# Moving the wait for the output weights to the first output projection, and identity matmuls on TensorE until the first weights land

## The chip, the cores and the metric

The kernel runs on one Trainium2 chip, on eight cores at once; each core does the same program on its own two of the sixteen sequences. The metric is the device time in microseconds (us) of the slowest core. TensorE (PE) multiplies matrices, with its weight loads shown apart (PEld); VectorE is DVE, ScalarE is ACT, GpSimd is POOL, and SyncE (SP) issues nearly all DMAs. ps, or banks, is the matmul output memory of eight banks; the arena is one large on-chip buffer from which every tile is cut.

## The reference

Two layers of a decoder, each with self attention or a selective scan, cross attention and a feed-forward part, and a layer norm after every residual addition. Only the first part is touched:

```python
def _L0_attn_ref(X, Wq, Wk, Wv, Wo):
    q = (X @ Wq).reshape(b, t, 16, 64).transpose(0, 2, 1, 3)
    k = (X @ Wk).reshape(b, t, 8, 64).transpose(0, 2, 1, 3)
    v = (X @ Wv).reshape(b, t, 8, 64).transpose(0, 2, 1, 3)
    q = q * cos + _rotate_half(q) * sin
    k = k * cos + _rotate_half(k) * sin
    ...
    att = 50.0 * jnp.tanh(jnp.einsum('bhqd,bhkd->bhqk', q, k) / 16.0 / 50.0)
    att = jax.nn.softmax(jnp.where(causal, att, -inf), axis=-1)
    y = jnp.einsum('bhqk,bhkd->bhqd', att, v)
    return y.transpose(0, 2, 1, 3).reshape(b, t, 1024) @ Wo
x = _layernorm(x + _L0_attn_ref(x, ...), axis=-1)
x = _layernorm(x + _L0_xattn_ref(x, ctx_1024, ...), axis=-1)
...
```

X of one core is two sequences of 128 tokens by 512. All matrices are float32.

## The kernel before

The program is written by hand for each engine: every engine has its own list of instructions in a fixed order, and they meet only in semaphores. Five stages follow each other: self attention (a), cross attention (b), experts (c), selective scan (d), normed attention with the last feed-forward (e). Work of the next stage is started inside the last part of the one before.

SP issues the loads of the start in one order, in `load_start`: the identity, x of sequence 0, the query weights in three pieces (0.5 MB for chunks 0 and 1 of the first half, 0.5 MB for chunks 2 and 3, 1 MB for the second half), small tables, the key weights (1 MB), the value weights (1 MB), x of sequence 1, the output weights Wo (2 MB), and after them the context and the weights of stage b. After these SP waits until all eight projections of stage a are done, and issues the first panels of stage c.

In stage a TensorE does, in this order, for sequence 0: `turn_x`, four transposes of x (line 112); `proj`, the projections to four banks of 512 columns, two for queries, one for keys, one for values, each from four chunks (line 231). Then, before the loop, it waits for Wo (line 324). In the loop body come `turn_x` of sequence 1, `turn_qk` of sequence 0 (twelve transposes, line 112, which wait for the rotated queries and keys that DVE and POOL make), `proj` 0 and 1 of sequence 1, `scores` (line 250), `proj` 2 and 3, and `mix_and_project`: `mix` (line 274), `turn_y` (line 112) and `out_proj` (line 296), which is the first to read Wo. A `proj` matmul of 512 columns stands in the trace as two records, a transpose as one, any other float32 matmul of 128 columns as two.

The banks that this part writes: x is turned into bank 4, projections go to banks 5 and 6, and `turn_qk` writes banks 0 to 2.

Of the kernel before, what the change touches and what calls it, by code (L numbers as in the profile page):

```python
# [17 lines left out]
P = 128  # L18
# [4 lines left out]
DMA = 16  # L23
# [30 lines left out]
def reused(eng, sem, value):  # L54

    if not isinstance(value, int) or value > 0:
        eng.wait_ge(sem, value)
# [51 lines left out]
def turn(pe, bank, tiles, ident):  # L109

    for i, tile in enumerate(tiles):
        last = pe.transpose(bank[:, i * P:(i + 1) * P], tile, ident)  # L112
    return last


def halves(tile, n=KC):

    return [tile[:, i * P:(i + 1) * P] for i in range(n)]
# [41 lines left out]
def stage_self_attention(sem, ps, arena, const, weights, x_loaded, src, dst):  # L160
# [4 lines left out]
    ident, minus_half = const["ident"], const["minus_half"]  # L165
    cos, sgnsin, causal = const["rope_cos"], const["rope_sgnsin"], const["causal"]
    Wqkv, Wo, q_loaded, kv_loaded, out_loaded, work = weights
# [45 lines left out]
    def tensor(pe, follower):  # L213
        def turn_x(b):
            pe.wait_ge(x_loaded[b], DMA)

            reused(pe, y_normed, (b - 1) * 4)
            turn(pe, ps[:, X_BANK, :], halves(src[b]), ident).then_inc(x_turned, 1)

        def proj(b, c, chunks=range(KC)):  # L220
            if c == 0:
                pe.wait_ge(xT_copied, b + 1)

                reused(pe, yT_copied, (b - 1) * 2)

            if c == 2:
                pe.wait_ge(rope_parts, b * 3 + 1)
            if c == 3:
                pe.wait_ge(rope_parts, b * 3 + 2)
            for k in chunks:  # L230
                last = pe.matmul(ps[:, P_BANK[c], :], xT[:, k, :], Wqkv[:, k, c * D:(c + 1) * D],  # L231
                                 start=(k == 0), stop=(k == KC - 1))
            if k == KC - 1:
                last.then_inc(projected, 1)
# [55 lines left out]
        def out_proj(b, chunks):  # L290
            pe.wait_ge(yT_copied, b * 2 + chunks[0] // 4 + 1)
            if chunks[0] == 0:

                pe.wait_ge(y_normed, b * 4 + 3)
            for k in chunks:
                last = pe.matmul(ps[:, O_BANK, :], yT[:, k, :], Wo[:, k, :], start=(k == 0), stop=(k == 7))
            return last

        def mix_and_project(b, last=False):

            for g in range(3):
                mix(b, g, last)
            turn_y(b, 0, last)
            mix(b, 3, last)
            out_proj(b, (0, 1))
            turn_y(b, 1, last)
            out_proj(b, (2, 3))
            out_proj(b, (4, 5, 6, 7)).then_inc(out_projected, 1)


        pe.wait_ge(const["ident_loaded"], DMA)
        turn_x(0)

        pe.wait_ge(q_loaded[0], DMA)
        proj(0, 0, (0, 1))
# [5 lines left out]
        proj(0, 2)  # L321
        pe.wait_ge(kv_loaded[1], DMA)
        proj(0, 3)
        pe.wait_ge(out_loaded, DMA)

        def body(b):
            turn_x(b + 1)
# [158 lines left out]
    def gpsimd(pool, follower):  # L486
# [25 lines left out]
        for g in (0, 2):  # L512
            mask(LAST, g)
        follower.start["gpsimd"](pool)
        norm_gpsimd(pool, LAST, norm, moments, rstd, minus_half)

    return Stage(None, tensor, scalar, vector, gpsimd, norm.out,
                 dict(projected=projected, out_projected=out_projected))

# [2325 lines left out]
```

## Time and profile before

| | |
|---|---|
| time, median of 3 runs | 545.64 us (545.62 to 566.42) |
| time of the profiled execution | 545.78 us |
| its span on the slowest core (core 4) | 543.7 us |
| spans of the eight cores | 530.5 to 543.7 us |
| PE busy on core 4 | 498.1 us (92%) |
| DVE busy | 351.9 us (65%) |
| ACT busy | 249.1 us (46%) |
| POOL busy | 140.1 us (26%) |

The span runs from the first to the last instruction of a core. Busy time is the sum over an engine's records, and the idle time before a group is put down to what released the engine last. The granted clock is that of TensorE, 1.00 at 2.4 GHz and 0.50 at 1.2 GHz; before the first change that was recorded on a core it is printed as 1.00 whatever it was, so for the first microseconds the distance between matmuls is the better witness.

### The profile page before, as it was taken

The numbers are of one execution on the slowest core, as the hardware profiler recorded it, in microseconds if no ns is written. First come the engines' busy times: TensorE is split into PE (matmuls) and PEld (weight loads), VectorE is DVE, ScalarE is ACT, GpSimd is POOL, SyncE is SP. The second block draws the span as 40 slices with busy tenths as digits, with TensorE's granted clock in tenths as the row PEclk, the third lists the DMA queues.
The fourth block names the chain that finished last, engine by engine and source line by source line (L and its number), as shares of the span: only waits on it lengthen the run. The fifth ranks groups of instructions, "written<-read, shape, count | busy, mean of one in ns | idle before, by whom it ended". The sixth has DMA issues, their size and how long they took to land.

```text
span 543.7 us, 6753 instructions; the slowest of 8 cores (530.5 to 543.7 us)
## 1 busy us (share of the span) xinstructions
PE 498.1 (92%) x2340; PEld 313.1 (58%) x2340; DVE 351.9 (65%) x600; ACT 249.1 (46%) x860; POOL 140.1 (26%) x89
## 2 busy tenths in 40 slices
PE   3879999999999999999899979799998998999994
PEld 1346565874653334444389958576776744665751
DVE  0503157418444999999773999799999674442733
ACT  0113424414314656660258757766877612641600
POOL 0204042201000000000100636355657037274401
PEclk9989999769989999999999989799998998999999
DMA  7992704000000899930035203106000405300001
GB/s 187 297 306 65 249 1 159 4 1 0 1 1 7 251 329 232 350 157 0 19 137 200 113 1 113 44 0 232 2 1 2 154 1 187 143 0 0 1 2 38
DMA packets 20328, 54.20 MB, mean 100 GB/s; under 512 B 5083, under 2 KB 6843, under 8 KB 16707
## 3 DMA queue, kind: packets, MB, share of 16 engines
q1 hardware_dynamic: 20294, 53.76, 29.5%
q8 instruction: 19, 0.31, 0.2%
q14 instruction: 15, 0.12, 0.1%
HBM read 53.18 MB, written 0.58 MB: 99 GB/s over the span
## 4 chain that ended last, share of the span: by engine, by line
PE 51%; DVE 19%; issue 11%; DMA 8%; SPq 6%; POOL 3%; ACT 1%; POOLq 1%; DVEq 0%
PE banks L105 14%; PE banks L1122 7%; PE banks L1584 6%; DVE arena L1859 6%; SPq L2675 4%; PE banks L2153 4%; PE banks L112 4%; DMA arena<-in_L_attn_Wo 3%; DVE arena L1867 3%; DMA arena<-in_L_ffn_expert_w 3%; PE banks L231 3%; DVE arena L1819 2%; PE banks L1595 1%; PE banks L2111 1%; PE banks L2131 1%
## 5 line engine op out<-in xcount | busy, mean ns | idle before, releaser
L105 PE MATMUL banks<-arena 128*128 128x512 f32 (+1 forms) x528 | 156.2, 451 | 13.1 <-issue 3.9
L105 PEld LDWEIGHTS banks<-arena 128*128 128x128 f32 x528 | 81.0, 194 | 78.5 <-issue 75.3
L1970 POOL TENSOR_TENSOR arena<-arena 128x2048 f32<-128x2048 f32 x15 | 68.1, 4541 | 71.1 <-DVE arena L1867 49.0
L1719 ACT ACTIVATE banks<-arena 128x127 f32<-128x127 f32 x256 | 75.8, 355 | 8.1 <-DVE arena L1859 8.1
L1859 DVE TENSOR_TENSOR_SCAN arena<-banks,arena 128x512 f32<-128x512 f32 x64 | 73.8, 1205 | 8.2 <-ACT banks L1719 8.2
L1584 PE MATMUL banks<-arena 128*128 128x128 f32 x512 | 63.1, 283 | 2.6 <-DVE arena L1867 2.6
L1584 PEld LDWEIGHTS banks<-arena 128*128 128x128 f32 x512 | 61.4, 199 | 4.1 <-DVE arena L1867 3.1
L157 POOL TENSOR_TENSOR arena<-arena 128x1 f32<-128x1 f32 x12 | 6.6, 551 | 215.8 <-DVE arena L139 215.8
L1122 PE MATMUL banks<-arena 128*128 128x512 f32 x128 | 59.1, 604 | 0.7 <-ACT arena L1164 0.7
L112 PE MATMUL banks<-arena 128*128 128x128 f32 x292 | 45.3, 298 | 12.0 <-DMA arena<-in_x 5.2
L112 PEld LDWEIGHTS banks<-arena 128*128 128x128 f32 x292 | 37.2, 157 | 24.5 <-issue 13.6
L1214 ACT ACTIVATE arena<-arena 128x128 f32<-128x128 f32 x112 | 32.9, 295 | 17.3 <-DVE arena L1298 10.4
L1122 PEld LDWEIGHTS banks<-arena 128*128 128x128 f32 x128 | 23.1, 190 | 26.9 <-issue 25.7
L1867 DVE TENSOR_TENSOR arena<-arena 128x2048 f32<-128x2048 f32 x15 | 34.6, 2309 | 0.0
L231 PE MATMUL banks<-arena 128*128 128x512 f32 x64 | 30.2, 627 | 4.3 <-DMA arena<-in_L_attn_Wq 3.3
L2153 PE MATMUL banks<-arena 128*128 128x512 f32 x64 | 28.1, 592 | 0.0
L231 PEld LDWEIGHTS banks<-arena 128*128 128x128 f32 x64 | 12.6, 202 | 20.4 <-issue 14.3
L1214 ACT ACTIVATION_READ_ACCUMULATOR arena<-arena 128x1 f32 x112 | 20.9, 187 | 0.0
L713 PEld LDWEIGHTS banks<-arena 128*128 128x128 f32 x128 | 19.8, 237 | 1.4 <-ACT arena L820 1.4
L713 PE MATMUL banks<-arena 128*128 128x17 f32 x128 | 19.6, 291 | 0.9 <-ACT arena L820 0.9
L2153 PEld LDWEIGHTS banks<-arena 128*128 128x128 f32 x64 | 11.9, 190 | 13.4 <-issue 13.4
L820 ACT ACTIVATE arena<-banks 128x512 f32<-128x512 f32 x16 | 9.5, 594 | 21.9 <-PE banks L112 21.9
(201 smaller groups left out, 673.9 us busy)
## 6 DMA issues: line engine op xcount, KB each, us to landing
arena<-in_L_ffn_router_w SPq DMA_DIRECT2D x8, 1024.0 KB, 7.9
arena<-in_L_ffn_expert_w SPq DMA_DIRECT2D x8, 1024.0 KB, 16.6
arena<-in_L_xattn_Wq SPq DMA_DIRECT2D x5, 1024.0 KB, 7.4
arena<-b_and_c SPq DMA_DIRECT2D x4, 1024.0 KB, 5.9
arena<-in_L_xattn_Wo SPq DMA_DIRECT2D x16, 256.0 KB, 5.6
arena<-in_L_attn_Wo SPq DMA_DIRECT2D x1, 2048.0 KB, 16.6
arena<-in_L_attn_W_in SPq DMA_DIRECT2D x1, 2048.0 KB, 12.9
arena<-in_L_attn_W_skip SPq DMA_DIRECT2D x1, 2048.0 KB, 18.6
```

What stands on the lines that cost most here:

```text
L105: last = pe.matmul(bank, stationary(c), moving(c), start=(c == 0), stop=(c == chunks - 1))
L112: last = pe.transpose(bank[:, i * P:(i + 1) * P], tile, ident)
L231: last = pe.matmul(ps[:, P_BANK[c], :], xT[:, k, :], Wqkv[:, k, c * D:(c + 1) * D], start=(k == 0), stop=(k == KC - 1))
L713: done = pe.matmul(ps[:, Y_BANK[half], h * 17:(h + 1) * 17], probT[:, n % 4, g * P:(g + 1) * P], V[:, 16 * half + h, :], start=True, stop= ...
L1122: pe.matmul(bank, xT[b][:, k, :], panel(2 * p + half)[:, k, :], start=(k == 0), stop=False)
L1214: last = act.activation(tile[n % 2][:, e, :], tile[n % 2][:, e, :], ACT.Copy, accum_out=part[b][:, e, 2 * p + kind:2 * p + kind + 1])
L1584: last = pe.matmul(ps[:, Y_BANK[i % 2], 0:TOK], ident, state[i % STATES][:, n, :], start=False, stop=(n == N - 1))
L1719: last = act.activation(ring(q)[:, n, 1:], dl[g][:, u, 1:], ACT.Exp, scale=A[:, u, k:k + 1])
L1859: dve.tensor_tensor_scan(flat, ring(q).rearrange("p n t -> p (n t)"), flat, 0.0, ALU.mult, ALU.add).then_inc(scanned, 1)
L1867: dve.tensor_tensor(state[i % STATES], state[i % STATES], Cb[g], ALU.mult).then_inc(weighed, 1)
L1970: pool.tensor_tensor(state[i % STATES], spread(dx[:, u, :], 1, N), Bb[g], ALU.mult).then_inc(inputs_ready, 1)
L2153: last = pe.matmul(ps[:, O_BANK, :], yT[:, h, :], Wo[h], start=(h == 0), stop=(h == H - 1))
```

## The change

Two edits, both in the instruction list of TensorE in stage a. The wait for the output weights leaves its place between the projections of sequence 0 and the loop, and stands in `out_proj`, ahead of the first chunk. And a helper `keep_clock` issues matmuls of the identity with itself into bank 0, six before the transposes of x of sequence 0 and sixteen after them; nothing reads what they write, and `turn_qk` writes over it later.

```diff
         def out_proj(b, chunks):
             pe.wait_ge(yT_copied, b * 2 + chunks[0] // 4 + 1)
             if chunks[0] == 0:
-
+                pe.wait_ge(out_loaded, DMA)
                 pe.wait_ge(y_normed, b * 4 + 3)
             for k in chunks:
                 last = pe.matmul(ps[:, O_BANK, :], yT[:, k, :], Wo[:, k, :], start=(k == 0), stop=(k == 7))
             return last
+
+        def keep_clock(pe, n):
+
+            for _ in range(n):
+                pe.matmul(ps[:, 0, 0:P], ident, ident, start=True, stop=True)
...
         pe.wait_ge(const["ident_loaded"], DMA)
+        keep_clock(pe, 6)
         turn_x(0)
+        keep_clock(pe, 16)
 
         pe.wait_ge(q_loaded[0], DMA)
         proj(0, 0, (0, 1))
...
         pe.wait_ge(kv_loaded[1], DMA)
         proj(0, 3)
-        pe.wait_ge(out_loaded, DMA)
 
         def body(b):
             turn_x(b + 1)
```

The first place is the start of TensorE's list, where line 302 is the matmul of `keep_clock`, line 112 a transpose, and line 231 a projection; the difference between before (-) and the change (+), with the semaphores waited for in brackets:

```order
-L112 MATMUL banks<-arena 128x128 [waits x0_loaded,ident_loaded]
-L112 MATMUL banks<-arena 128x128 x3
...
+L302 MATMUL banks<-arena 128x128 [waits ident_loaded]
+L302 MATMUL banks<-arena 128x128 x5
+L112 MATMUL banks<-arena 128x128 [waits x0_loaded]
+L112 MATMUL banks<-arena 128x128 x3
+L302 MATMUL banks<-arena 128x128 x16
 L231 MATMUL banks<-arena 128x512 [waits a_xT_copied,a_q0_loaded]
```

The identity's arrival now releases six matmuls, and only the transposes behind them wait for x; sixteen more stand ahead of the first projection.

The second place is the end of the projections of sequence 0, the turn of x of sequence 1 and the turn of queries and keys:

```order
 L231 MATMUL banks<-arena 128x512 [waits a_rope_parts,a_kv1_loaded]
 L231 MATMUL banks<-arena 128x512 x3
-L112 MATMUL banks<-arena 128x128 [waits x1_loaded,a_out_weight_loaded]
+L112 MATMUL banks<-arena 128x128 [waits x1_loaded]
 L112 MATMUL banks<-arena 128x128 x3
 L112 MATMUL banks<-arena 128x128 [waits a_roped]
```

The transposes of x of sequence 1 wait for that x alone; the next wait on this engine is for the rotated queries and keys (a_roped).

The third place is the first output projection, line 296:

```order
-L296 MATMUL banks<-arena 128x512 [waits a_y_normed,a_yT_copied]
+L296 MATMUL banks<-arena 128x512 [waits a_y_normed,a_out_weight_loaded,a_yT_copied]
 L296 MATMUL banks<-arena 128x512
```

It is here that the output weights are now waited for.

## Rows read from the trace of the kernel before

**Rows 1.** All cores: span in us and mean granted TensorE clock.

```profile
core 0: 542.8 us, clock 0.964
core 1: 532.0 us, clock 0.982
...
core 4: 543.7 us, clock 0.961
```

**Rows 2.** Chain of work that ended last, core 4: start, duration, what.

```profile
13.58 16.60 DMA arena<-in_L_attn_Wo
...
321.04 3.57 PE banks L1584 x32
```

**Rows 3.** TensorE in order of time, core 4: start, duration, what [idle before <-releaser].

```profile
5.20 1.09 PE L112 MATMUL banks<-arena 128*128 128x128 f32 x4 [5.20 <-DMA arena<-in_x]
9.56 8.89 PE L231 MATMUL banks<-arena 128*128 128x512 f32 x16 [3.28 <-DMA arena<-in_L_attn_Wq]
19.52 7.13 PE L231 MATMUL banks<-arena 128*128 128x512 f32 x16 [1.06 <-DMA arena<-in_L_attn_Wk]
30.23 3.60 PE L112 MATMUL banks<-arena 128*128 128x128 f32 x16 [3.57 <-DMA arena<-in_L_attn_Wo]
33.66 7.03 PE L231 MATMUL banks<-arena 128*128 128x512 f32 x16
40.62 2.00 PE L250 MATMUL banks<-arena 64*128 64x256 f32 x16
...
53.62 1.98 PE L296 MATMUL banks<-arena 128*128 128x512 f32 x4
...
61.03 1.69 PE L112 MATMUL banks<-arena 128*128 128x128 f32 x14
```

**Rows 4.** Stretches of core 4: busy us (records) by engine, PEclk, DMA share, GB/s.

```profile
9.56:13.14 3.58, 3.58 (x4) 1.52 (x5) 0.00 (x0) 0.00 (x0) 0.00 (x0) 1.00 1.02 350
13.14:18.45 5.31, 5.31 (x13) 2.10 (x11) 3.94 (x13) 0.21 (x1) 1.26 (x1) 1.00 0.91 253
26.65:30.23 3.58, 0.01 (x2) 0.01 (x1) 0.00 (x0) 0.60 (x1) 0.00 (x0) 1.00 1.04 328
30.23:33.66 3.43, 3.43 (x16) 3.43 (x17) 0.00 (x0) 1.77 (x3) 0.00 (x0) 0.51 0.98 308
33.66:40.62 6.96, 6.96 (x18) 2.86 (x16) 1.29 (x2) 0.62 (x2) 1.26 (x1) 1.00 0.91 304
```

**Rows 5.** Loads of the start on core 4: issues (first and last start), time to landing.

```profile
L2632 SPq DMA_DIRECT2D arena<-in_ident x1: 373/373/373, 0.7 to 0.7; - x1
DMA to landing us min/median/max: 1.9/1.9/1.9
L2636 SPq DMA_DIRECT2D arena<-in_L_attn_Wq x3: 426/469/470, 1.6 to 2.6; - x3
DMA to landing us min/median/max: 7.9/8.8/11.2
L2645 SPq DMA_DIRECT2D arena<-in_x x1: 2982/2982/2982, 10.6 to 10.6; - x1
DMA to landing us min/median/max: 3.9/8.4/12.9
```

**Rows 6.** Time order, core 4, POOL; then waits of SP: total, times, longest.

```profile
24.63 1.26 POOL L492 TENSOR_TENSOR arena<-arena 128x512 f32<-128x512 f32 x1 [2.50 <-DVE arena L428]
...
SPq L2627 <- PE banks L231: 11.5, 1, 11.5
```

**Rows 7.** TensorE in order of time, core 0, columns as in rows 3.

```profile
29.52 3.67 PE L112 MATMUL banks<-arena 128*128 128x128 f32 x16 [3.03 <-DMA arena<-in_L_attn_Wo]
...
41.24 2.00 PE L250 MATMUL banks<-arena 64*128 64x256 f32 x16
```

**Rows 8.** Stretches of core 4, then core 1, columns as in rows 4.

```profile
101.00:119.00 18.00, 17.44 (x77) 14.99 (x75) 1.47 (x5) 3.81 (x8) 1.26 (x1) 0.53 0.00 1
...
100.00:119.00 19.00, 18.44 (x144) 14.17 (x143) 6.02 (x14) 7.23 (x14) 2.88 (x3) 0.91 0.00 1
```

## The prediction

> **What bounds the kernel now.** I read the spans of the cores first: core 4 is the slowest with 543.7 us, core 1 needs 532.0, and the mean clock falls with the span, 0.961 against 0.982 [rows 1]. The profiled execution took 545.78 us, 2.1 us more than that span and 0.14 us more than the median of 545.64, so I work out a difference against it and take it off the median. TensorE is busy for 92% of the span, so what counts is where it stands still on the chain that ends last, and at which clock it runs. The chain of waits begins with a long piece, from the issue of Wo at 13.58 us to its landing 16.60 us later, at 30.2 [rows 2]. TensorE in order of time shows what it does there: it is idle for 3.57 us between the last projection of sequence 0, which ends at 26.65, and the transposes at 30.23, released by Wo [rows 3]. The first work that reads Wo is the output projection at 53.62 [rows 3], 23 us after it landed. The stretches show the second cost: just behind that idle time the clock is 0.51, and 16 transposes take 3.43 us [rows 4]. At 2.4 GHz 14 of them take 1.69 us [rows 3], 0.12 each.
>
> Ahead of that there are three more waits of TensorE: 5.20 us for x, 3.28 us for the first query weights, 1.06 us for the key weights [rows 3]. In the projections of the queries four records take 3.58 us and the next twelve 5.31 us [rows 4], 0.90 and 0.44 us each, a ratio of two: the engine began at 1.2 GHz and rose to 2.4 at 13.1 us, although the clock column prints 1.00 for both stretches, having no change to go by.
>
> **The moved wait.** On core 4 TensorE is ready at 26.65. What else do the transposes need? x of sequence 1 was issued at 10.6 and took at most 12.9 us, so it lies there at 23.5 [rows 5]. Rotated queries and keys are done when POOL's third sum ends, at 24.63 + 1.26 = 25.9 [rows 6]; `turn_qk` would ask for them at 26.65 + 4 x 0.12 = 27.1, so 1.2 us to spare. The idle time of 3.57 us goes whole, then. Since TensorE no longer stands still there, I take the clock to stay at 2.4 GHz: 16 transposes at 0.12 take 1.9 us in place of 3.43, so 1.5 us more. The eight projections of sequence 1 take 6.96 us at clock 1.00 [rows 4]; at the 0.43 to 0.44 of their kind nothing is left there, 0.1 us at most. Sum: 3.57 + 1.5 + 0.1 = **5.2 us**. Scores, at 40.62 before, should start at 35.4.
>
> The wait itself costs nothing in its new place, 53.62 - 5.2 = 48.4 against a landing at 30.2. Wo's load is issued by SP, in the same order, and nothing of this moves. SP's next act, the first panels of stage c, waits 11.5 us for the eighth projection [rows 6]; it will come 5.2 us earlier and still wait some 6 us, and with it the panels start earlier by the same amount. Everything behind is released by TensorE or by what follows it, so I carry the 5.2 us to the end.
>
> How much this differs by core: core 0 shows idle time of 3.03 us, then 3.67 us for the transposes, and scores at 41.24 [rows 7]. The stretch from its end of work, 29.52 - 3.03 = 26.49, to its scores is 14.75 us, where 1.9 + 6.9 = 8.8 us of work stands; it would gain 5.9. So a core gains 5.2 to 5.9, and I take the 5.2 of the core that ends last.
>
> **The identity matmuls.** No row has one; the nearest is the float32 matmul of 128 by 128, 32 records in 3.57 us, 16 matmuls, 0.22 us each at 2.4 GHz [rows 2], so 0.45 at 1.2 GHz. The identity lands at 0.7 + 1.9 = 2.6 [rows 5]. Six at 0.45 end at 5.3, beside a wait for x that ended at 5.20 [rows 3]: transposes and copy are late by 0.1 us, and 2 us of slack stand behind them before the query weights arrive at 9.56. Sixteen more begin at about 6.4. With a rise after 3.6 us of work, as at 9.56 to 13.1 [rows 4], the clock is up at 6.4 and they end at 10.0; if it takes twice as long they end at about 11.7; never up, 16 x 0.45 takes them to 13.6. I take 10 to 11.7. So they run past the arrival of the first query weights at 9.56 by 0.4 to 2 us, but the 16 records of the two query projections then take 16 x 0.43 = 6.9 us in place of 8.89 [rows 3]: they end at 17 to 18.6 in place of 18.45. The second half of the query weights, issued at 2.6 and 11.2 us under way, is there at 13.8 [rows 5], and is asked for at 13.4 to 15.
>
> What do up to 1.5 us bring? Nothing on core 4: the key weights land at 19.52 and TensorE was already waiting for them, for 1.06 us [rows 3]. It will wait for 1 to 2.5 us instead. Bounds from the rows: a gain of 0 where the keys land last, 0.5 us where a core worked without a gap, and a loss of 1 us if the clock stays down until 13.6 (20.5 against 19.52). I take 0.
>
> Here a rule can be weighed. The rows say that the time won before the key weights is given back in waiting for them. The Trainium skill, page "TensorE: Matmul & The Clock Gate", Part 1, says that the throttled clock is the default and that activity releases it; by that alone the earlier activity would pay off in full, which is rival F. The trace agrees with the mechanism (0.90 against 0.44 us), but not with its being worth anything on core 4.
>
> **Rivals.**
>
> *A, the clock falls while TensorE waits for the key weights.* For it: on core 0 an idle time of 3.03 us was enough for half clock [rows 7], and 1 to 2.5 us is not far off; against it, the 1.06 us of core 4 was not followed by a fall, since its 16 records took 7.13 us [rows 3], 0.45 each. A stretch at half clock like the 3.43 us one [rows 4] costs 1.7 us, if it lies on the key and value projections: gain 3.5, 542.1 us; twice that, 543.8. The same page, Part 1, tells of a clock that falls again when the engine idles, which is this rival.
>
> *B, nothing is won:* another wait takes the place of Wo's, or a later stage ends on a transfer that doesn't move. The rotated keys are only 1.2 us ahead, and if POOL or DVE were late by 5 us it would be so. But they depend on the projection before, not on anything the change slows. 545.6 us.
>
> *C, slower:* the slowest core spends more time at half clock later. Core 4 runs at 0.53 from 101 to 119 us, where core 1 has 0.91 [rows 8], and the 11.7 us between their spans is half of the difference in time at half clock (twice 0.021 x 544 = 23 us). So the price is 0.5 us per us at half clock, and the change moves where the engine's small pauses stand relative to the clock's decisions. It decides from 10.4 us of added half clock on: mean 0.961 down to about 0.951. With 14 us added: 545.6 - 5.2 + 7 = 547.4. Against it: the pauses themselves are the same, and the eight cores already show good and bad cases, the worst of which sets the time.
>
> *D, the same thing the other way:* the slowest cores lose part of that stretch, or the gain is core 0's 5.9 plus the 0.5 at the start and a little more. With 10 us less of half clock 535.4; without it 539.2.
>
> *E, the identity matmuls stay at half clock* until 13.6: 1 us lost, 541.4.
>
> *F, the warm start is worth its full price:* the four slow records save 4 x 0.45 = 1.8 us, as they would if the key weights landed before 17 us on the core that ends last: 538.6. Against it is the wait of 1.06 us for them; for it, that the landing differs from core to core. The clock page of the Trainium skill named above is on its side.
>
> **How the numbers follow.** Forecast 545.64 - 5.2 = **540.4 us**, chance 0.66, with its own range 539 to 541.3. A 0.13, B 0.05, C 0.04, D 0.04, E 0.04, F 0.04. For eight in ten I take 538.2, a core gaining 5.9 + 0.5 and 1 more, to 543.2, most of A, all of E and F. Two per cent, 10.9 us, is about what a measurement of this kernel can tell from no change; all of this but the far ends of C and D is within it. Faster by over 2% (under 534.7) needs D with over 11 us of half clock less: 0.02. Slower by over 2% (over 556.6) needs C with 32 us more: 0.01. Within: 0.97.
>
> **What would show it.** Right: no idle time of TensorE released by Wo; the transposes at line 112 start where the last projection ends, on core 4 near 26.7, and 16 of them take 1.9 us; no half clock between 25 and 40 us; scores at 35 to 36; 22 identity matmuls in 44 records from 2.6 on, ending at 10 to 11.7; the query projections at 0.43 us a record; a wait for the key weights of 1 to 2.5 us and the key projection at 0.43. Wrong: half clock after 19 us (A); the transposes of queries and keys waiting for POOL, or a wait for Wo at the output projection (B); a mean clock of the slowest core below 0.951 (C) or above 0.98 (D). The forecast also fails if the distance between scores at line 250 and the end of the span, 503 us on core 4 before, is no longer 503.

## The result, and the profile after

The changed kernel takes 540.15 us, the median of five runs (537.4 to 543.2 in the four that are compared), against 545.64 before: a ratio of 0.9888 with a 95% interval of 0.9848 to 0.9927. The forecast was 540.4, the range 538.2 to 543.2. Set aside are one execution of the changed kernel, 614.36 us with cores 4 to 7 at a mean clock of 0.80 to 0.83, and two of the five of before, 566.4 and 566.6 us. The profiled execution is the longest of those compared, 543.22 us, with spans of 524.3 to 541.1 us:

```profile
core 0: 524.3 us, clock 0.990
...
core 3: 537.4 us, clock 0.963
...
core 5: 541.1 us, clock 0.958
...
core 7: 532.8 us, clock 0.970
```

Core 5 is now the slowest. Its TensorE in order of time, in the columns of [rows 3]:

```profile
2.56 2.93 PE L302 MATMUL banks<-arena 128*128 128x128 f32 x12 [2.56 <-DMA arena<-in_ident]
5.28 1.06 PE L112 MATMUL banks<-arena 128*128 128x128 f32 x4
6.13 4.28 PE L302 MATMUL banks<-arena 128*128 128x128 f32 x32
10.25 7.03 PE L231 MATMUL banks<-arena 128*128 128x512 f32 x16
19.36 7.17 PE L231 MATMUL banks<-arena 128*128 128x512 f32 x16 [2.08 <-DMA arena<-in_L_attn_Wk]
26.36 1.91 PE L112 MATMUL banks<-arena 128*128 128x128 f32 x16
28.11 7.03 PE L231 MATMUL banks<-arena 128*128 128x512 f32 x16
35.07 2.00 PE L250 MATMUL banks<-arena 64*128 64x256 f32 x16
```

Line 302 is the identity matmul. The 3.57 us of idle time that Wo's landing ended [rows 3] are gone: the transposes start at 26.36, right behind the projections, 16 of them in 1.91 us against 3.60. The eight projections behind them take 7.03 us and scores start at 35.07. On every core the idle time is gone and the transposes take 1.91 us. The mean start of the scores over the eight cores was 40.5 us before, and is 34.7 now (33.3 to 37.3), 5.8 us earlier. The stretches of the same core, columns as in [rows 4]:

```profile
26.36:35.07 8.71, 8.71 (x33) 4.60 (x31) 1.29 (x2) 2.56 (x5) 1.26 (x1) 1.00 1.01 310
94.00:111.00 17.00, 16.43 (x86) 15.52 (x86) 2.92 (x7) 5.05 (x10) 1.27 (x1) 0.56 0.01 2
```

The clock is full where it was 0.51 [rows 4]. The second row is the stretch that [rows 8] shows for core 4 of before; it is at half clock here too, on seven of the eight cores in place of four. From the start of scores to the end of the span the slowest core needed 503.1 us before and needs 506.0 now. So the profiled execution shows 541.1 - 543.7 = -2.6 us, of which -5.6 at the start and +3.0 later; the other three that are compared came out lower.

Where do the 3 us arise? Not in the stretch just shown: from scores to the first output projection of cross attention the slowest core took 74.7 us before and takes 75.0 now, and was at half clock there both times. Behind that point it took 428.3 us and takes 431.0, and there half clock came two times more. Core 5 of after, then the same work on core 4 of before, which came some 5 us later:

```profile
123.00:127.00 4.00, 4.00 (x6) 1.70 (x7) 3.90 (x7) 1.89 (x3) 0.00 (x0) 0.57 0.00 0
270.00:274.00 4.00, 4.00 (x24) 4.00 (x23) 1.93 (x7) 1.08 (x3) 0.20 (x2) 0.57 0.95 379
```

```profile
127.00:132.00 5.00, 4.67 (x24) 2.41 (x24) 4.86 (x9) 3.00 (x5) 0.00 (x0) 1.00 0.00 0
274.00:279.00 5.00, 5.00 (x46) 4.84 (x45) 2.74 (x13) 3.65 (x12) 0.55 (x1) 1.00 0.45 188
```

Adding up the clock of each microsecond behind that point gives about 32 us of half clock for core 5 now and 26 for core 4 before; at 0.5 us for each, the 6 us more are the 3 us.

On cores 3 and 7 something else shows. Core 3:

```profile
19.88 8.83 PE L231 MATMUL banks<-arena 128*128 128x512 f32 x16 [2.82 <-DMA arena<-in_L_attn_Wk]
28.55 1.91 PE L112 MATMUL banks<-arena 128*128 128x128 f32 x16
...
37.26 2.00 PE L250 MATMUL banks<-arena 64*128 64x256 f32 x16
```

TensorE waited 2.82 us for the key weights, and the 16 records behind them took 8.83 us in place of 7.13: the clock had fallen to half. Core 7 did the same after a wait of 2.06 us. That is rival A, with its price of 1.7 us, on two cores of eight, and neither is the slowest.

### The profile page after: what moved, and what is told of

The parts are those of the page before. It is cut to its first block, busy times and chain, and to the rows that moved or that the text cites. A ratio compares the mean times of both kernels' runs of the same rounds, so it can differ in the third digit from the quotient of the medians.

```text
span 541.1 us, 6839 instructions; the slowest of 8 cores (524.3 to 541.1 us)
## 1 busy us (share of the span) xinstructions
PE 504.6 (93%) x2384; PEld 320.0 (59%) x2384; DVE 352.0 (65%) x600; ACT 248.7 (46%) x860; POOL 140.1 (26%) x89
## 4 chain that ended last, share of the span: by engine, by line
PE 61%; DVE 17%; issue 10%; DMA 5%; ACT 3%; POOL 2%; SPq 1%; POOLq 0%; DVEq 0%
PE banks L105 18%; PE banks L1128 11%; PE banks L1590 6%; DVE arena L1865 6%; PE banks L231 4%; PE banks L2159 4%; PE banks L112 3%; DMA arena<-in_L_ffn_expert_w 3%; DVE arena L1873 3%; DMA arena<-in_L_attn_Wk 2%; PE banks L1601 1%; PE banks L2117 1%; PE banks L2137 1%; PE banks L296 1%; PE banks L719 1%
## 5 line engine op out<-in xcount | busy, mean ns | idle before, releaser
L105 PE MATMUL banks<-arena 128*128 128x512 f32 (+1 forms) x528 | 158.1, 455 | 13.4 <-issue 3.9
L1590 PE MATMUL banks<-arena 128*128 128x128 f32 x512 | 63.1, 283 | 2.6 <-DVE arena L1873 2.6
L112 PE MATMUL banks<-arena 128*128 128x128 f32 x292 | 43.3, 288 | 3.2 <-DVE arena L2409 0.8
L1220 ACT ACTIVATE arena<-arena 128x128 f32<-128x128 f32 x112 | 32.9, 295 | 17.3 <-DVE arena L1304 10.4
```

Source lines behind the costliest of these rows:

```text
L105: last = pe.matmul(bank, stationary(c), moving(c), start=(c == 0), stop=(c == chunks - 1))
L1220: last = act.activation(tile[n % 2][:, e, :], tile[n % 2][:, e, :], ACT.Copy, accum_out=part[b][:, e, 2 * p + kind:2 * p + kind + 1])
L1590: last = pe.matmul(ps[:, Y_BANK[i % 2], 0:TOK], ident, state[i % STATES][:, n, :], start=False, stop=(n == N - 1))
```

## The experiments

The runs were made on three other chips, called A, B and C here. On them the granted clock has a third level that no core showed in the two profiles above: 0.81, for some 160 us at a time. (The 614.36 us above, at mean clocks of 0.80 to 0.83, suggest that the first chip has it too.) Each ratio below is to the kernel before on the same chip. On A and B every execution of before had cores at the third level, so a ratio there contains that level and is not the worth of the edit alone. What is free of it is the mean span of the undisturbed cores, those with a mean clock of 0.95 or more: in every trace read, a core under 0.95 had the 0.81 level, and the others had only full and half. The table gives, over all executions, how many core spans had a mean clock under 0.95, and the mean span of the others. No ratio could be formed for three of the runs.

| kernel | A: under 0.95, mean of others | B | C |
|---|---|---|---|
| before | 128 of 136, 535.6 us | 76 of 136, 536.8 us | 48 of 176, 537.6 us |
| changed | 38 of 48, 532.5 | 12 of 56, 530.9 | |
| moved wait alone | 22 of 48, 531.3 | 4 of 48, 531.4 | |
| identity matmuls alone | 98 of 104, 533.9 | 68 of 96, 535.5 | |
| changed, 8 more identity matmuls | 40 of 64, 533.1 | | |
| before, 20 identity matmuls ahead of the wait for Wo | | | 18 of 112, 537.1 |
| moved wait, 1 more per round in stage b | | | 10 of 64, 529.6 |
| moved wait, 2 more per round in stage b | | 4 of 48, 530.2 | 12 of 48, 531.0 |

### One part of the change at a time

The moved wait alone leaves both calls of `keep_clock` out:

```diff
-        keep_clock(pe, 6)
         turn_x(0)
-        keep_clock(pe, 16)
```

The identity matmuls alone keep the wait at its old place:

```diff
             if chunks[0] == 0:
-                pe.wait_ge(out_loaded, DMA)
...
         proj(0, 3)
+        pe.wait_ge(out_loaded, DMA)
```

Expected on chip A, of the changed kernel, the moved wait alone, and the identity matmuls alone:

> The changed kernel once more, beside the others of this call. Both theories: 540 us, between 538 and 543, with the slowest core another than before from run to run.

> Theory 1 (all of the gain comes from the moved wait, since the warm start is given back in waiting for the key weights): 540.4 us, scores at 34.5 to 36.5 on the cores, and no half clock between 25 and 40 us. Theory 2 (the identity matmuls carry a part, 1 to 2 us, since keys land early on the slowest core): 541.5 to 542.5, the projections of sequence 0 ending 1 to 2 us later than in the changed kernel.

> The identity matmuls with the wait for Wo at its old place. Theory 1: 545.6 us, no gain, TensorE standing for Wo until 28 to 31 us and half clock behind it. Theory 2: also no more than 0.5 us, since Wo's landing then sets the time whatever came before it; where the two differ is the wait-only run. A third outcome, slower by 1 us or more, would say that the identity matmuls themselves cost something later.

Measured on A: changed 0.98 (0.970 to 0.990), identity matmuls alone 1.006 (0.9995 to 1.013), the moved wait alone no ratio. None of the times expected came out as written, since every execution on this chip had cores at 0.81, so these ratios say little on the edits. The start of the program can be read all the same. With the moved wait alone scores start at 34.1 to 35.1 us on all eight cores, mean 34.5, against 34.7 for the changed kernel on the first chip.

The same three were run again on chip B, where the clock is often undisturbed:

> The changed kernel again, for comparison with the other three. 540 us where the clock is only ever full or half; scores (line 250) at 33.9 to 37.5, spread by the fall to half clock in the wait for the key weights.

> The moved wait alone, again. Theory 1 (the identity matmuls give nothing): same time as the changed kernel within its interval, scores at 34.1 to 35.2 on every core as in the first run of it. Theory 3, new after the first runs (the identity matmuls bring the 0.81 clock on early, at 15 us, by starting all cores at once): the changed kernel has more cores with 0.81 stretches before 160 us than this one, and is slower by several us wherever that clock appears; where it doesn't appear on either, no difference.

> The identity matmuls with the wait for Wo at its old place, again. Theory 1: the time of the kernel before, 545.6, +-1, where the clock is only full or half. Theory 3: where the 0.81 clock appears, it appears from 15 us on most cores, and the time is no better than that of the kernel before.

Measured on B: changed 0.948 (0.943 to 0.954), moved wait alone 0.952 (0.947 to 0.957), identity matmuls alone 1.002 (0.997 to 1.007). In the executions with no core under 0.95 the changed kernel took 537.0, 538.5 and 538.7 us, the moved wait alone 538.6 to 541.5 in five. TensorE of core 7 with the moved wait alone:

```profile
4.81 1.09 PE L112 MATMUL banks<-arena 128*128 128x128 f32 x4 [4.81 <-DMA arena<-in_x]
9.18 15.74 PE L231 MATMUL banks<-arena 128*128 128x512 f32 x32 [3.28 <-DMA arena<-in_L_attn_Wq]
24.75 1.91 PE L112 MATMUL banks<-arena 128*128 128x128 f32 x16
26.50 7.03 PE L231 MATMUL banks<-arena 128*128 128x512 f32 x16
33.46 2.00 PE L250 MATMUL banks<-arena 64*128 64x256 f32 x16
```

Without any identity matmul the query, key and value projections end at 24.75, the transposes take 1.91 us and scores start at 33.46. Over the two traces of each, one on B and one elsewhere, scores start on average at 34.4 us with the moved wait alone and at 34.2 with the identity matmuls as well; with the identity matmuls alone at 40.0 on B. The undisturbed cores on B end on average 5.4 us earlier than with the kernel before when the wait alone is moved, 5.9 with both edits, and 1.3 with the identity matmuls alone. Theory 1 holds in the main: the moved wait carries the gain.

Whether the identity matmuls are worth anything is not settled below 2 us. The undisturbed executions on B lean to them (537.0 to 538.7 us against 538.6 to 541.5), but the intervals of the two ratios overlap, and the means of the undisturbed cores say -0.5 us on B and +1.2 on A. Against them stands what all executions show. The medians of all on B are 555.1 us with both edits and 540.1 with the moved wait alone. Counted afterwards over all chips, 8 of 51 executions with identity matmuls at the start took over 610 us, and 1 of 107 without them.

The starts of the scores spread more than expected: 32.9 to 37.9 us with the moved wait alone, where 34.1 to 35.2 were written down, and 32.4 to 34.4 with both edits, for 33.9 to 37.5. The 37.9 is core 2, where TensorE waited 1.88 us for the key weights and the 16 records behind them took 8.83 us. So rival A's fall in that wait does not need the identity matmuls.

### The third clock level

The ratio of 0.952 on B is far from the 0.989 of the first chip. Undisturbed cores gain 5.4 us on B, much as on the first chip; the rest of the ratio is that every execution of before had cores at 0.81 there, and five of six with the moved wait had none. There is no trace of before from B. The kernel before was run with its own trace on chip C:

> The kernel before with its own trace, on a chip of this study. If the moved wait's gain of 30 us on the last chip came from the 0.81 clock: this trace has 0.81 stretches from 35 to 37 us on, some 5 us after TensorE restarts behind the wait for Wo, on half or more of its cores, and 565 to 570 us. If the clock is only full and half here: 545.6 us as on the first chip.

It took 569.6 us, median. TensorE of core 3 there, the slowest at 567.2 us, then its stretches, and those of core 1, which ended at 542.2:

```profile
29.90 3.62 PE L112 MATMUL banks<-arena 128*128 128x128 f32 x16 [4.01 <-DMA arena<-in_L_attn_Wo]
33.35 7.59 PE L231 MATMUL banks<-arena 128*128 128x512 f32 x16
40.87 2.39 PE L250 MATMUL banks<-arena 64*128 64x256 f32 x16
```

```profile
30.00:35.00 5.00, 5.00 (x20) 4.11 (x21) 0.00 (x0) 2.39 (x4) 0.00 (x0) 0.67 1.00 313
36.00:100.00 64.00, 63.14 (x265) 36.82 (x263) 22.27 (x53) 18.18 (x35) 17.47 (x16) 0.82 0.37 110
```

```profile
30.00:35.00 5.00, 4.77 (x23) 3.14 (x24) 0.00 (x0) 2.06 (x4) 0.00 (x0) 1.00 1.01 311
36.00:100.00 64.00, 61.68 (x337) 38.37 (x335) 31.89 (x68) 23.88 (x45) 20.86 (x23) 1.00 0.35 118
```

Core 3 waits for Wo for 4.01 us, starts again, and from 38 us on stands at the third level, 0.82 as a mean from 36 to 100, where core 1 has 1.00; the scores of line 250 take 2.39 us in place of 2.00. Cores 2 and 3 show it from 38 us, 8 us after the restart, cores 4 and 5 from 171, the other four not at all. Half the cores were expected to have it from 35 to 37 on; a quarter had it, and somewhat later. (All such onsets are written down 2 to 3 us too early in the expectations.) The identity matmuls alone, which keep the wait, show more of it on B: all eight cores went to 0.81 between 38 and 40 us there, and 0.82 stands on core 4 from 36 to 100:

```profile
36.00:100.00 64.00, 63.12 (x277) 37.48 (x276) 23.59 (x56) 19.34 (x36) 17.47 (x16) 0.82 0.35 110
```

With the wait for Wo moved away, none of the traces shows it setting in between 30 and 40 us. It still comes elsewhere: on A from 161 us on with the moved wait alone (core 4), and from about 18 to 19 us, in the middle of the first projections, with the identity matmuls in (core 4 of the changed kernel):

```profile
16.00:25.00 9.00, 7.19 (x18) 2.91 (x17) 5.05 (x15) 1.50 (x2) 3.79 (x3) 1.00 1.00 314
30.00:90.00 60.00, 58.37 (x302) 34.91 (x301) 27.75 (x61) 20.21 (x38) 19.85 (x22) 1.00 0.49 153
162.00:280.00 118.00, 116.85 (x226) 46.44 (x225) 86.88 (x157) 52.88 (x287) 0.55 (x1) 0.81 0.47 153
```

```profile
12.00:17.00 5.00, 5.00 (x12) 1.90 (x10) 2.99 (x12) 0.21 (x1) 0.43 (x1) 1.00 0.97 284
18.00:25.00 7.00, 6.52 (x13) 2.89 (x14) 3.58 (x12) 1.50 (x2) 1.89 (x2) 0.81 0.99 288
30.00:100.00 70.00, 69.12 (x287) 39.87 (x285) 25.44 (x58) 19.98 (x37) 17.48 (x16) 0.81 0.43 131
```

Theory 3 of the expectations said that identity matmuls bring the level on early. On A it appeared there in the traces of all three kernels that have them, on 17 of their 24 cores from 18 or 19 us and on one from 25, and not in the moved wait alone; the table agrees (38 of 48 against 22 of 48 on A, 12 of 56 against 4 of 48 on B). On B it did not come early: with the identity matmuls alone no core showed 0.81 before 38 us, and no core of the changed kernel had the level in its traces on B and on the first chip. So the early onset is seen on A in three traces of one execution each, against one trace without it, and nowhere else; that the identity matmuls cause it is not shown.

The Trainium skill, page "TensorE: Matmul & The Clock Gate", Part 1, tells of a peak-current limiter that gives 13 of 16 clock pulses once three cores of a die run dense matmuls. The measured 0.81 is that ratio; that it is the same limiter is not shown. The page says that it takes the whole die; here cores 2 and 3 had it without cores 0 and 1, and in all executions on the three chips the cores under 0.95 came in the same pairs, 0 and 1, 2 and 3, 4 and 5, 6 and 7, 289 times, never one core without its neighbour. The measurement decides. Nor did dense work on eight cores bring it on each time: no core had it in the profiles of before and after.

What brings it on? One run kept the wait for Wo and let TensorE work through it:

```diff
         proj(0, 3)
+        for _ in range(20):
+            pe.matmul(ps[:, 0, 0:P], ident, ident, start=True, stop=True)
         pe.wait_ge(out_loaded, DMA)
```

> The kernel before, the wait for Wo kept, with twenty identity matmuls (4.5 us) ahead of it, so that TensorE works while it waits. Theory 4 (the 0.81 clock comes from TensorE of all cores standing still and then starting together on dense matmuls): the 0.81 stretches from 36 us go, and the time is 545.6 less 1.5 to 2 us for the half clock, plus up to 1.5 us where twenty are too many: 544 to 546. Theory 5 (it comes from the dense matmuls of all cores as such, which a wait only lines up): 0.81 still from 36 us or earlier, 565 to 570 us. On a chip without that clock both say 544 to 546.

Measured on C: 0.997 (0.992 to 1.002), 543.3 to 546.9 us in the six executions with no core under 0.95, near the 544 to 546 expected (544.4 to 550.2 in the six of before), and 562 to 574 in the other eight. The half clock behind the wait is gone (16 transposes in 1.91 to 1.96 us), and scores start at 39.2 us on average against 40.7 for before on C: 1.5 us, the term that the prediction gave to it. In the one trace the 0.81 level sets in at 169 us and not at 38. Its core 2:

```profile
25.60 4.63 PE L325 MATMUL banks<-arena 128*128 128x128 f32 x40
30.44 1.96 PE L112 MATMUL banks<-arena 128*128 128x128 f32 x16 [0.22 <-DMA arena<-in_L_attn_Wo]
```

```profile
30.00:36.00 6.00, 5.78 (x27) 3.55 (x27) 0.12 (x1) 2.06 (x4) 0.00 (x0) 1.00 0.99 313
36.00:100.00 64.00, 61.69 (x335) 38.26 (x333) 32.09 (x68) 23.66 (x45) 20.61 (x23) 1.00 0.38 117
170.00:260.00 90.00, 90.00 (x172) 35.82 (x171) 74.92 (x137) 44.33 (x249) 0.00 (x0) 0.81 0.62 200
```

The count is 18 of 112, against 48 of 176 for before on the same chip. It points to theory 4, a standstill and a joint start, but one trace and counts this near to each other don't prove it, and before too had two cores that went to 0.81 at 171 us only; what sets the level off stays open.

### More identity matmuls ahead of the key weights

```diff
+        keep_clock(pe, 8)
         pe.wait_ge(kv_loaded[0], DMA)
         proj(0, 2)
```

> The changed kernel with eight more identity matmuls ahead of the wait for the key weights. If the fall to half clock in that wait (seen on two of eight cores, 8.83 in place of 7.13 us for 16 records) sets the time in some runs: 539 us and a narrower spread of runs, no 8.83 us piece, at most 0.6 us lost on cores where the keys have landed already. If later half-clock stretches decide instead: 540 +- 1, the same spread as the changed kernel.

No ratio: all eight executions had cores at 0.81. The piece of 8.83 us is gone where the clock is undisturbed: on cores 6 and 7 the 16 records behind the wait take 7.03 us, with no idle time. But scores start at 34.1 and 35.1 us there, no earlier than with the moved wait alone. The mean of the undisturbed cores, 533.1 us, is not below the 532.5 of the changed kernel on that chip. No gain is seen at the end.

### The thin matmuls of cross attention

On seven of the eight cores of after the clock fell to half at about 94 to 111 us, where matmuls of 17 columns and transposes alternate in eight rounds of four transposes each. The first try puts two identity matmuls ahead of the transposes of each round of sequence 0, on the moved wait alone; a second try puts one (`range(1)`):

```diff
+            if not last:
+                for _ in range(2):
+                    pe.matmul(ps[:, bank, 0:P], ident, ident, start=True, stop=True)
             turn(pe, ps[:, bank, :], halves(prob_tile(n)), ident).then_inc(prob_turned, 1)
```

> The moved wait alone, with two more identity matmuls ahead of each of the eight transposes of probabilities of sequence 0 in cross attention (16 matmuls, 3.6 us at full clock). If the half clock from about 92 to 110 us, which 7 of 8 cores of the changed kernel had, comes from the thin matmuls there: that stretch goes, 6 to 8 us won against 3.6 spent, so the slowest core is 3 to 4 us faster, 536.5. If it doesn't go: 3.6 to 7 us slower than the moved wait alone.

> The moved wait with two identity matmuls ahead of each of those transposes, again: 534 to 537.7 as on the last chip, no half-clock stretch longer than 7 us between 90 and 110.

> The moved wait with one identity matmul ahead of each of the eight transposes in cross attention instead of two. If one is enough to keep the clock up: 1.8 us less than with two, 533 to 535. If not: half clock again from 92 us on part of the cores, 538 to 541.

The best measure is the way from the start of scores to the first output projection of cross attention, by core. With the moved wait alone (B) it is 68.7 to 68.9 us on four cores and 73.4 to 75.2 on the four that fall to half clock; in the profile of after 68.7 on one core and 71.1 to 76.0 on seven. With two identity matmuls it is 71.6 to 72.1 on all sixteen cores of two traces. With one it is 70.3 to 70.7 on all eight. Core 0 with the moved wait alone, then with one identity matmul per round, columns as in [rows 4]:

```profile
92.00:108.00 16.00, 15.44 (x84) 15.03 (x82) 2.79 (x7) 4.54 (x9) 1.26 (x1) 0.55 0.00 0
```

```profile
90.00:103.00 13.00, 12.76 (x114) 12.42 (x113) 4.88 (x10) 6.34 (x11) 1.27 (x1) 1.00 0.01 3
```

The clock is 1.00 where it was 0.55. So one each costs 1.7 us on cores that would not have fallen, and saves up to 5.7 on those that would; as the slowest core counts, it is a gain. Two each cost 3 us and save up to 4.4.

At the end, two each took 534.2 to 537.7 us in the five undisturbed executions on B, against 538.6 to 541.5 in the five of the moved wait alone on the same chip: medians of 536.5 and 538.9, and the two ranges don't meet. That is near the 536.5 us expected. (Their ratios to before, 0.945, 0.939 to 0.950, and 0.952, overlap.) Again on C two each gave 538.8 us in the one undisturbed execution, above the 534 to 537.7 expected, and no half clock longer than 7 us at 90 to 110. One each took 536.6 to 539.1 us on C, where 533 to 535 was expected, a ratio of 0.981 (0.977 to 0.986). The clock was kept up as hoped, but the slowest core also pays for half clock elsewhere. The moved wait alone did not run on C, so what one each adds to it is shown by the way above and not by the time. Once more the 0.81 level was the larger thing, on two cores of the one trace:

```profile
core 0: 525.8 us, clock 0.990
...
core 3: 529.9 us, clock 0.986
core 4: 555.0 us, clock 0.932
core 5: 554.9 us, clock 0.931
```

```profile
150.00:166.00 16.00, 15.31 (x37) 6.14 (x35) 7.48 (x17) 4.47 (x21) 0.55 (x1) 0.95 0.00 1
168.00:271.00 103.00, 102.54 (x196) 40.82 (x195) 80.49 (x144) 47.02 (x259) 0.00 (x0) 0.81 0.57 174
275.00:325.00 50.00, 48.77 (x324) 43.56 (x323) 31.44 (x69) 26.60 (x75) 10.34 (x5) 0.81 0.42 127
328.00:357.00 29.00, 25.61 (x177) 20.52 (x175) 26.75 (x35) 22.16 (x66) 13.59 (x3) 1.00 0.22 70
```

From 168 to 325 us core 4 runs at 0.81, and it ends 21 to 29 us behind the six others.

## Why the prediction was right, and where it was not

**The moved wait.** Idle time of 3.57 us gone, transposes from 3.43 to 1.9 us, scores 5.2 us earlier on the core that ends last. Measured: gone on every core, 1.91 us, scores 5.6 us earlier on the new slowest core than on the old one and 5.8 on average. The moved wait alone gives the same (34.4 us on average over two traces, against 40.5). The point that the wait costs nothing in its new place held: no wait for Wo is seen. The spread was drawn too narrow: "a core gains 5.2 to 5.9" was read from two cores, and by the same working the eight cores of before give 4.1 to 6.5. Core 4 itself started scores at 34.3 and not at 35.4; its key weights came earlier and it waited 0.40 us for them, not 1.06.

**The identity matmuls.** Predicted: 0.45 us each at first, ending at 10 to 11.7, the query projections at 0.43, and nothing won. Measured: six in 2.72 us, ends at 9.7 to 11.3 us, 7.03 us for 16 records, and scores at 34.2 us on average with them against 34.4 without. The wait for the key weights was said to be 1 to 2.5 us; it was 0 to 2.8.

**Rival A** was given 0.13 as the case that decides. It came, but on two cores that did not end last, with the predicted price of 1.7 us. The argument that 1.06 us of idle time without a fall speaks against it was weak: 2.06 and 2.82 us were enough on two cores, and 2.08 us on core 5 was not. How long the idle time is does not decide by itself.

**The step that missed** is "I carry the 5.2 us to the end" with its test that 503 us stay 503. They became 506 on the slowest core of the profiled execution, since half clock came there for 6 us more behind the first output projection of cross attention, at 123 to 127 and 270 to 273 us. That is the mechanism of rival C in small, and it took back 3 of the 5.6 us. The stretch of thin matmuls before that point fell on seven cores rather than four, which costs 2.8 us in the mean of the eight cores, but nothing on the slowest, which fell there both times. Whether the change makes that more frequent stays open: with the moved wait alone four cores fell in that stretch on B and seven on A, with the changed kernel on B five. So the 541.1 us span is not the sum that was forecast, and the agreement of the median to 0.25 us is partly luck. The executions compared spread from 537.4 to 543.2; those of before lay within 0.1 us on the first chip, but from 544.4 to 550.2 on C.

**What was not foreseen at all** is the level 0.81. The rivals on the clock (A, C, D and E) knew only full and half. The wait for Wo was sized at 5.2 us; on B, where every execution of before had cores at that level, the medians lie 29 us apart (569.5 for before against 540.1 with the wait moved). That the level followed the wait there is argued from the traces of the identity matmuls alone on B and of before on C, not seen in one of before on B.

## What to carry to other kernels

Put a wait at the first instruction that reads the data: ahead of that it cost the idle time and the half clock behind it, and the medians on one chip lie 29 us apart. Warming TensorE up ahead of a transfer that lands last won nothing that could be measured here. Identity matmuls inside a stretch of thin matmuls, where the clock falls during work, won about 2.4 us on the slowest core on the same chip (two per round, medians of 536.5 against 538.9 us), their own 3 us included; one per round costs 1.7 and kept the clock up as well. Look at the granted clock of all cores, for the slowest core pays for every fall.

## What the runs showed of the hardware

- TensorE's granted clock can be 0.81 for about 160 us (168 to 325 us on core 4 above). There it put that core 21 to 29 us behind the others, and it came to two neighbouring cores together in all 289 cases. Chips differ: 128 of 136 core spans of before had a mean clock under 0.95 on A, 76 of 136 on B, 48 of 176 on C.
- The length of a wait did not decide whether half clock followed. Waits for the key weights of 1.88 us (core 2, moved wait alone on B) and 2.06 us (core 7 of after) brought it, one of 2.08 us (core 5 of after) did not, and neither did one of 3.50 us for Wo (core 1, before on C): the 16 transposes behind it took 1.97 us.
- A stretch in which TensorE is busy for 16.43 of 17 us can still run at 0.56. With one more 128-column identity matmul per round the same work ran at 1.00.
